# Expert layers of a mixture block: second layer with rows on partitions, copies and turned rows ahead in each step

## The chip, the cores and the metric

The kernel runs on one core of one Trainium2 chip. The metric is the device time of one execution in microseconds (us), the median of several. A result within about half a per cent of the time before can't be told from no change.

## What is computed

A block on 16 x 512 rows of 128 numbers: causal attention with 16 heads behind a layer norm, a residual, and then a feed-forward part, again with layer norms and a residual. In the feed-forward part every row goes through one shared expert and through the two of twelve routed experts that score highest for it. The change lies in the routed experts alone:

```
logits = (xf @ Wr + br) / TAU
top_val, top_idx = top_k(logits, 2)
top_w = softmax(top_val)
h = einsum('nd,edh->enh', xf, We1) + be1[:, None, :]
act = _geglu(h)
yE = einsum('enh,ehd->end', act, We2) + be2[:, None, :]
yr = einsum('end,ne->nd', yE, w)
```

Here xf has 8192 rows of 128, We1 is 128 x 768 for each expert, We2 is 384 x 128, geglu(a, g) is a * gelu(g), and w holds the softmax weights of the two picked experts.

## The kernel before

Attention comes first, then a stage with the shared expert in which each row is also scored and scattered, by GpSimd's indirect DMAs, into a table in device memory ordered by expert (`xs_dram`). Then comes the stage of the routed experts, and last a stage that picks each row's two results up again, adds them and normalises.

The routed stage has `ROUTED` = 76 steps, written once for each engine as `expert_tile(ns, n)` and run by `expert_steps`: 8 steps unrolled, 48 in a hardware loop with 8 in its body, the rest unrolled. Steps 0 to 62 take 256 rows of one expert (`PAIRED`, two halves of 128), the last 13 take 128. Which expert a step has is known only at run time (`etile`), so its weights are copied by a loaded index into a fixed place with two buffers: ScalarE copies the first layer (`w1_cur`, line 1012), VectorE the second (`w2_cur`, line 1841).

There is no scheduler. Each engine's own program sets its order, and semaphores tie the engines together. In step n before the change:

- SyncE loads the rows and the bias columns (`be_cur`) of step n+3 (lines 582, 584).
- TensorE runs the first layer of step n (lines 1404, 1405: three chunks, gate and value, weights stationary, 256 rows moving), turns the rows of step n+1 (line 1392, one transpose for each half), runs the second layer of step n-1 (line 1416: three matmuls, weights stationary, so that features lie on partitions), and turns the second layer of step n-2 back (line 1424, one transpose for each half).
- ScalarE takes the gelu of each chunk (line 1024), with the copy of step n+1's weights behind the first of them, copies the turned rows of n+1 (line 1016), and adds the second bias to the second layer of n-1 (line 1034).
- VectorE works out where each row's result goes and its weight (`routed_as`, lines 1817 to 1826), forms the hidden layer (line 1837), copies the second weights, and multiplies the turned result of step n-2 by the weights (line 1849).
- GpSimd scatters that result to `ys_dram` (line 806), one indirect DMA for each half.

The places and weights of the results are kept in rings of four, so that line 1821 waits until the scatter of four steps earlier has landed. All of this is in 32-bit floats, and a matmul of the program is two matmul records with a weight load each in the trace.

```
h = slice(0, halves(ns))
second = xs[:, ring, h, SECOND_E]
...
if ns >= 4:
    wait_apart(dve, s_yst[ns % 2], stored(ns - 4, n - 4), s_passed)
dve.tensor_tensor(place_cur[:, ring, h], xs[:, ring, h, PLACE], second, ALU.add)
```

Of the kernel before, what the change touches and what calls it, by code (L numbers as in the profile page):

```python
# [5 lines left out]
ALU = mybir.AluOpType  # L6
# [6 lines left out]
P = 128  # L13
# [46 lines left out]
YT_BANK, Y_BANK = 6, 7  # L60
# [106 lines left out]
def build(nc, a, out):  # L167
    with ExitStack() as ctx:
# [51 lines left out]
        yT = v_flat[:, 1024:2048].rearrange("p (a t) -> p a t", a=2)  # L220
# [36 lines left out]
        be_rows = sb("be_rows", [E * 7, P])  # L257
        beT = sb("beT", [P, E, 8])
        be_cur = sb("be_cur", [P, 8, 8])
# [6 lines left out]
        xsT, ysT = (quad_area[:, at:at + 2 * RT].rearrange("p (a t) -> p a t", a=2) for at in (2048, 3072))  # L266
        ys = quad_area[:, 4096:4096 + 2 * RT].rearrange("p (a h c) -> p a h c", a=2, h=2)
        w1_cur = quad_area[:, 6 * 1024 - 4 * HR:].rearrange("p (a x) -> p a x", a=2)
        w2_cur = outT_area[:, 0:2 * HR].rearrange("p (a x) -> p a x", a=2)
        w_proj = sb("w_proj", [P, C])  # L270
# [30 lines left out]
        place_cur = sb("place_cur", [P, 4, 2], I32)  # L301
        weight_cur = sb("weight_cur", [P, 4, 2])
        weight_other = sb("weight_other", [P, 4, 2])
# [14 lines left out]
        beT_dram = nc.dram_tensor("beT_dram", [E, P, 8], F32).ap()  # L318
# [37 lines left out]
        s_hide = sem("expert_hidden_ready"); s_w1c = sem("w1_cur_ready"); s_w2c = sem("w2_cur_ready"); s_yeT = sem("expert_yT_done"); s_yeTsb = sem("expert_yT_ready")  # L356
        s_ye = sem("expert_y_done"); s_yesb = sem("expert_y_ready"); s_yst = [sem(f"ys_stored{n}") for n in range(2)]
# [101 lines left out]
        def _(sp):  # L459
# [4 lines left out]
            for n in (2, 3, 4):  # L464
# [7 lines left out]
                (be_rows[0:6 * E], a["L0_ffn_be1"].rearrange("e (k p) -> (e k) p", p=P)),  # L472
                (be_rows[6 * E:7 * E], a["L0_ffn_be2"])]
# [96 lines left out]

            sp.wait_ge(s_beTsb, 1)
# [61 lines left out]
        def _(pool):  # L633
# [166 lines left out]
            def expert_tile(ns, n):  # L800
                if 0 <= ns - 2:
                    pool.wait_ge(s_wt, 5 * n - 8)
                    wait_apart(pool, s_yesb, n - 1, s_passed)
                    for h in range(halves(ns - 2)):
                        at = bass.IndirectOffsetOnAxis(ap=place_cur[:, (ns - 2) % 4, h:h + 1], axis=0)
# [20 lines left out]
        def _(act):  # L826
# [118 lines left out]
            act.wait_ge(s_w2, 176)  # L945
# [57 lines left out]
            act.activation(beT[:, :, 7], iota_f[:, ROUTED:ROUTED + E], ACT.Copy)  # L1003
            act.activation(beT[:, :, 6], ps[:, BE_TURN, 6 * E:7 * E], ACT.Copy).then_inc(s_beTsb, 1)
# [3 lines left out]
            act.wait_ge(s_we, 16 * 2 * E)  # L1008

            def copy_w1(ns, n):  # L1010
                e = act.value_load(etile[0:1, bass.ds(n, 1)], min_val=0, max_val=E - 1)
# [25 lines left out]
            copy_w1(0, 0)  # L1037
# [16 lines left out]
        def _(pe):  # L1054
# [186 lines left out]
            def step(gs, g):  # L1241
# [4 lines left out]
                for at, (kind, n) in enumerate(items(gs)):  # L1246
# [26 lines left out]
                    if (kind, n) == ("exp", 3) and gs == TAIL:  # L1273
                        pe.wait_ge(s_w2, 176)
# [32 lines left out]
            pe.transpose(ps[:, BE_TURN, 0:7 * E], be_rows[:], ident[0:7 * E, 0:7 * E]).then_inc(s_beT, 1)  # L1307
# [87 lines left out]
            def expert_tile(ns, n):  # L1395
                if ns < ROUTED:
# [10 lines left out]
                if ns + 1 < ROUTED:  # L1407
# [503 lines left out]
```

## Time and profile before

| | before |
|---|---|
| runs, us | 1181.59, 1185.63, 1186.27 |
| median, us | 1185.63 |
| the profiled execution: its own time, us | 1182.42 |
| its span, first to last instruction, us | 1180.7 |
| TensorE busy, share of the span | 86% |
| VectorE busy | 70% |
| ScalarE busy | 63% |
| GpSimd busy | 54% |
| mean DMA rate, GB/s | 91 |
| mean granted TensorE clock, share of full | 0.962 |

The span is 1.7 us shorter than the execution's own time. Busy shares are means over stages with different limits, so what a change to one stage is worth has to be read in that stage. TensorE's busy time is modelled at its ends: whether it runs without a gap is seen better from the distance between the starts of its instructions. In the rows a line number is that of the code above; tiles that share memory have one name (`quad_area` holds the hidden layer, the first layer's weights, the turned rows and the results, `outT_area` the second layer's weights, `ps` is PSUM, `row_area` the loaded rows).

### The profile page before, as it was taken

The page shows a single profiled execution, that of the slowest core. Times are in us where ns is not written, and L with a number is a line of the kernel's source. Part 1 is how long each engine was busy: PE and PEld are TensorE (multiplying, and loading weights), DVE is VectorE, ACT ScalarE, POOL GpSimd, SP SyncE. Part 2 cuts the span into 40 slices and gives each one's busy share as a digit, 9 for nine tenths or more (in the row PEclk, how much of TensorE's full clock was granted, in tenths as well). Part 3 has the DMA queues.
Part 4 walks back from the last instruction along what each step waited for, and adds up shares of the span by engine and source line. Part 5 has one row for each costly group of instructions (what it writes and reads, how often), then busy time and mean ns, then how long its engine had stood idle before and what let it go on. Part 6 is the DMA issues. An engine that isn't in the chain of part 4 may idle for free. (4 is left out here: it accounts for less than half of the span.)

```text
span 1180.7 us, 31510 instructions
## 1 busy us (share of the span) xinstructions
PE 1019.0 (86%) x8446; PEld 608.8 (52%) x8446; DVE 830.3 (70%) x2411; ACT 742.6 (63%) x1311; POOL 632.6 (54%) x1195
## 2 busy tenths in 40 slices
PE   4488888988888898987788998866999999999875
PEld 3453333333333333333345665535888888888732
DVE  5677887778777877777779998433666666666637
ACT  4577777777777767775655666414666666666616
POOL 4236666666666666664423777771444444444344
PEclk9899999999999999998996999878999999999988
DMA  8313333333332333333243111112222222221166
GB/s 217 94 47 93 99 96 103 95 100 87 97 108 86 99 95 99 100 99 111 71 150 115 54 54 57 54 60 68 61 64 64 64 58 63 62 65 54 43 224 210
DMA packets 135606, 107.47 MB, mean 91 GB/s; under 512 B 32203, under 2 KB 127874, under 8 KB 135538
## 3 DMA queue, kind: packets, MB, share of 16 engines
q1 hardware_dynamic: 124722, 87.45, 26.3%
q0 software_dynamic: 8544, 17.78, 4.2%
q10 hardware_dynamic: 2272, 1.45, 0.4%
q8 instruction: 28, 0.46, 0.2%
q14 instruction: 40, 0.33, 0.1%
HBM read 55.96 MB, written 50.69 MB: 90 GB/s over the span
## 5 line engine op out<-in xcount | busy, mean ns | idle before, releaser
L1542 DVE TENSOR_REDUCE maxima<-ps 128x8 f32<-128x1024 f32 x320 | 381.2, 1220 | 119.4 <-PE ps L1164 107.3
L916 ACT ACTIVATE pT_area<-ps 128x1024 f32<-128x1024 f32 x320 | 327.1, 1024 | 138.0 <-PE ps L1196 136.8
L704 POOL TENSOR_SCALAR_AFFINE_SELECT pT_area<-pT_area 128x256 f32<-128x256 f32 (+1 forms) x448 | 190.3, 439 | 103.7 <-ACT pT_area L916 103.2
L806 POOL DMA_INDIRECT ys_dram<-quad_area,place_cur x139 | 133.0, 957 | 192.6 <-issue 135.7
L1237 PE MATMUL ps<-pT_area,quad_area 128*32 128x512 f32 (+3 forms) x2048 | 190.7, 446 | 0.0
L796 POOL DMA_INDIRECT xs_dram<-quad_area,idx_cur x128 | 123.1, 962 | 74.9 <-issue 73.6
L1196 PE MATMUL ps<-quad_area 64*128 64x512 bf16 (+3 forms) x1024 | 125.5, 302 | 39.4 <-DVE maxima L1542 37.9
L1404 PE MATMUL ps<-quad_area 128*128 128x256 f32 (+1 forms) x456 | 130.0, 367 | 6.3 <-issue 4.5
L1405 PE MATMUL ps<-quad_area 128*128 128x256 f32 (+1 forms) x456 | 128.5, 364 | 0.0
L1164 PE MATMUL ps<-quad_area 61*128 61x128 bf16 (+2 forms) x1792 | 126.2, 242 | 0.0
L1024 ACT ACTIVATE xnT<-ps,be_cur 128x256 f32<-128x256 f32 (+1 forms) x228 | 94.4, 447 | 47.6 <-PE ps L1405 47.3
L1837 DVE SCALAR_TENSOR_TENSOR quad_area<-ps,be_cur,xnT 128x256 f32<-128x256 f32 (+1 forms) x228 | 97.1, 457 | 37.4 <-ACT xnT L1024 35.1
L1164 PEld LDWEIGHTS ps<-quad_area 61*128 61x128 bf16 x1792 | 65.1, 95 | 79.3 <-issue 67.0
L1416 PE MATMUL ps<-quad_area,outT_area 128*128 128x256 f32 (+1 forms) x456 | 103.0, 362 | 0.9 <-DVE outT_area L1841 0.9
L1405 PEld LDWEIGHTS ps<-quad_area 128*128 128x128 f32 x456 | 84.4, 192 | 9.8
L1404 PEld LDWEIGHTS ps<-quad_area 128*128 128x128 f32 x456 | 79.5, 192 | 16.2 <-ACT quad_area L1012 5.7
L1196 PEld LDWEIGHTS ps<-quad_area 64*128 64x128 bf16 x1024 | 39.9, 94 | 83.6 <-DVE maxima L1542 67.3
L1416 PEld LDWEIGHTS ps<-quad_area,outT_area 128*128 128x128 f32 x456 | 76.8, 191 | 7.6 <-DVE outT_area L1841 1.1
L1012 ACT ACTIVATE quad_area<-pT_area 128x768 f32 x76 | 64.1, 843 | 17.8 <-issue 17.7
L1237 PEld LDWEIGHTS ps<-pT_area,quad_area 128*32 128x32 f32 x2048 | 40.9, 108 | 57.9 <-issue 51.8
L1173 PE MATMUL ps<-mask_of,mask_to 64*128 64x256 bf16 x512 | 50.8, 275 | 19.6 <-DMA quad_area<-qk_dram 6.9
L1034 ACT ACTIVATE quad_area<-ps,be_cur 128x256 f32<-128x256 f32 (+1 forms) x76 | 34.7, 456 | 45.1 <-PE ps L1416 44.9
(237 smaller groups left out, 1523.1 us busy)
## 6 DMA issues: line engine op xcount, KB each, us to landing
qk_dram<-split_area SPq DMA_DIRECT2D x192, 128.0 KB, 2.3
quad_area<-qk_dram SPq DMA_DIRECT2D x256, 96.0 KB, 2.3
row_area<-xs_dram SPq DMA_DIRECT2D x63, 132.0 KB
pT_area<-ys_dram SPq DMA_DIRECT2D x16, 512.0 KB, 5.0
pT_area<-in_L_ffn_We SPq DMA_DIRECT2D x12, 384.0 KB, 7.0
out_dram<-pT_area SPq DMA_DIRECT2D x7, 512.0 KB, 2.9
xs_dram<-row_area SPq DMA_DIRECT2D x5, 528.0 KB, 4.2
split_area<-in_L_ffn_We SPq DMA_DIRECT2D x12, 192.0 KB, 3.6
```

Of the source, the lines that this page charges most:

```text
L704: return pool.affine_select(out=blocks, in_=blocks, compare_op=ALU.is_ge, fill=0.0, base=0, pattern=[[0, count], [1, P]], channel_multipli ...
L796: pool.indirect_dma_start(xs_dram, at, rows_cur[:, b % DEPTH, t, :], None).then_inc(s_scat[par], 16)
L806: pool.indirect_dma_start(ys_dram, at, ys[:, ns % 2, h, :], None).then_inc(s_yst[ns % 2], 16)
L916: act.activation(pT[:, gs % 2, n, :], ps[:, bank:bank + 2, :].rearrange("p a b -> p (a b)"), ACT.Exp).then_inc(s_exp, 1)
L1164: return pe.matmul(ps[:, bank + rg, at:at + keys], rows(2 * rg + head, 0, qt * P, qt * P + P, slot, ROWS - 3), rows(2 * rg + head, 1, firs ...
L1196: last = pe.matmul(ps[:, bank + rg, at:at + w], rows(2 * rg + head, 1, kb * P, kb * P + P, slot, ROWS), rows(2 * rg + head, 0, kb * P, T, ...
L1237: last = pe.matmul(ps[32 * i:32 * i + 32, bank, kb * P:T], v_cur[:, slot, kb, i, :], pT[:, buf, n, 512 * rg + at:512 * rg + at + w], start ...
L1404: pe.matmul(ps[:, ring, 0:w], w1_cur[:, par, HR + k * P:HR + (k + 1) * P], xsT[:, par, 0:w], start=True, stop=True)
L1405: pe.matmul(ps[:, ring, RT:RT + w], w1_cur[:, par, k * P:(k + 1) * P], xsT[:, par, 0:w], start=True, stop=True).then_inc(s_he, 1)
L1416: last = pe.matmul(ps[:, YT_BANK, 0:w], w2_cur[:, par, k * P:(k + 1) * P], hidT[:, par, k, 0:w], start=(k == 0), stop=(k == CHUNKS - 1))
L1542: dve.tensor_reduce(to, ps[:, bank:bank + 2, :].rearrange("p a (j k) -> p a j k", k=P), AX, ALU.max).then_inc(s_mxf, 1)
L1837: dve.scalar_tensor_tensor(out=hidT[:, par, k, 0:w], in0=ps[:, ring, RT:RT + w], scalar=be_cur[:, ns % 8, k:k + 1], in1=gelE[:, ring, 0:w] ...
```

## The change

- The second layer is computed the other way round: the hidden layer is stationary and the weights move, for each half and chunk one matmul of 128 columns. Rows then lie on partitions and nothing is turned back. The two result banks alternate (`Y_BANKS`).
- The second bias is now a row that is the same on all partitions: all twelve are loaded once into `be2_all`, VectorE copies the step's into `be2_cur`, adds it to the result out of PSUM, and multiplies in place by the weights (`weigh`). ScalarE's pass with the bias goes. The columns kept for the first bias shrink from 8 to 7.
- VectorE's copy of the second weights, with the new bias row, comes first in its step (`copy_second`).
- TensorE turns the rows of step n+1 first in step n, and ScalarE copies them first.
- ScalarE reads the expert's number at the start of the step.
- `routed_as` compares and combines in one operation, takes four operations in place of five, and runs for step n+1 at the end of step n. Places and weights are in rings of eight.

Core of the diff:

```diff
@@ SyncE
+            sp.dma_start(be2_all, a["L0_ffn_be2"].rearrange("(o e) c -> o (e c)", o=1).broadcast_to([P, E * C])).then_inc(s_we, 16)
...
-                        wait_apart(sp, s_wt, 5 * n, s_passed)
+                        wait_apart(sp, s_wt, 4 * n, s_passed)
@@ ScalarE, expert_tile
+                if ns + 1 < ROUTED:
+                    e = expert_of(n + 1)
+                    copy_xsT(ns + 1, n + 1)
                 if ns < ROUTED:
...
                         if k == 0 and ns + 1 < ROUTED:
-                            copy_w1(ns + 1, n + 1)
-                if ns + 1 < ROUTED:
-                    copy_xsT(ns + 1, n + 1)
-                if 0 <= ns - 1 < ROUTED:
-
-                    act.wait_ge(s_yeT, n)
-                    w = width(ns - 1)
-                    act.activation(ysT[:, (ns - 1) % 2, 0:w], ps[:, YT_BANK, 0:w], ACT.Identity,
-                                   bias=be_cur[:, (ns - 1) % 8, 6:7]).then_inc(s_yeTsb, 1)
+                            copy_w1(ns + 1, e)
@@ TensorE, expert_tile
+                if ns + 1 < ROUTED:
+                    turn_rows(ns + 1, n + 1)
                 if ns < ROUTED:
...
-                if ns + 1 < ROUTED:
-                    turn_rows(ns + 1, n + 1)
                 if 0 <= ns - 1 < ROUTED:
...
                     pe.wait_ge(s_w2c, n)
-                    ge(pe, s_yeTsb, n - 1)
+                    ge(pe, s_yeb, n - 2)
                     for k in range(CHUNKS):
                         pe.wait_ge(s_hide, CHUNKS * (n - 1) + k + 1)
-                        last = pe.matmul(ps[:, YT_BANK, 0:w], w2_cur[:, par, k * P:(k + 1) * P], hidT[:, par, k, 0:w],
-                                         start=(k == 0), stop=(k == CHUNKS - 1))
-                    last.then_inc(s_yeT, 1)
-                if 0 <= ns - 2 < ROUTED:
-
-                    pe.wait_ge(s_yeTsb, n - 1)
-                    ge(pe, s_yesb, n - 2)
-                    for h in range(halves(ns - 2)):
-                        last = pe.transpose(ps[:, Y_BANK, h * P:(h + 1) * P], ysT[:, ns % 2, h * P:(h + 1) * P], ident[:])
+                        for h in range(halves(ns - 1)):
+                            last = pe.matmul(ps[:, Y_BANKS[par], h * C:(h + 1) * C], hidT[:, par, k, h * P:(h + 1) * P],
+                                             w2_cur[:, par, k * C:(k + 1) * C], start=(k == 0 and h == 0),
+                                             stop=(k == CHUNKS - 1 and h == halves(ns - 1) - 1))
                     last.then_inc(s_ye, 1)
@@ VectorE, routed_as
-                dve.tensor_scalar(second, second, be_cur[:, ns % 8, 7:8], None, ALU.is_equal).then_inc(s_wt, 1)
-                wait_apart(dve, s_wt, 5 * n + 1, s_passed)
-                if ns >= 4:
-                    wait_apart(dve, s_yst[ns % 2], stored(ns - 4, n - 4), s_passed)
...
+                if ns >= 8:
+                    wait_apart(dve, s_yst[ns % 2], stored(ns - 8, n - 8), s_passed)
+                dve.scalar_tensor_tensor(out=place_cur[:, kept, h], in0=second_e, scalar=expert, in1=xs[:, ring, h, PLACE],
+                                         op0=ALU.is_equal, op1=ALU.add).then_inc(s_wt, 1)
...
@@ VectorE
+            def copy_second(ns, n):
+
+                ge(dve, s_ye, n - 1)
+                e = dve.value_load(etile[0:1, bass.ds(n, 1)], min_val=0, max_val=E - 1)
+                dve.tensor_copy(w2_cur[:, ns % 2, :], we2[:, bass.ds(e * HR, HR)]).then_inc(s_w2c, 1)
+                dve.tensor_copy(be2_cur[:, ns % 4, :], be2_all[:, bass.ds(e * C, C)]).then_inc(s_b2c, 1)
...
             def expert_tile(ns, n):
                 if ns < ROUTED:
                     par, w = ns % 2, width(ns)
-                    routed_as(ns, n)
+                    copy_second(ns, n)
                     for k in range(CHUNKS):
...
                 if 0 <= ns - 2:
...
+                    weigh(ns - 2, n - 2)
+                if ns + 1 < ROUTED:
+                    routed_as(ns + 1, n + 1)
+
+            def weigh(ns, n):
...
+                dve.wait_ge(s_ye, n + 1)
+                wait_apart(dve, s_b2c, n + 1, s_passed)
+                wait_apart(dve, s_wt, 4 * n + 4, s_passed)
+                if ns >= 2:
+                    dve.wait_ge(s_yst[par], stored(ns - 2, n - 2))
+                dve.tensor_tensor(to, ps[:, Y_BANKS[par], 0:C * h].rearrange("p (h c) -> p h c", h=h), bias, ALU.add).then_inc(s_yeb, 1)
+                wait_apart(dve, s_yeb, n + 1, s_passed)
+                dve.tensor_tensor(to, to, w.rearrange("p (h o) -> p h o", o=1).broadcast_to([P, h, C]), ALU.mult).then_inc(s_yesb, 1)
```

How the order moves, first on TensorE, in one of the unrolled steps of 256 rows. The rows of the kernel before, from the start of a step:

```order
L1404 MATMUL ps<-quad_area 128x256
L1405 MATMUL ps<-quad_area 128x256
L1404 MATMUL ps<-quad_area 128x256
L1405 MATMUL ps<-quad_area 128x256
L1404 MATMUL ps<-quad_area 128x256
L1405 MATMUL ps<-quad_area 128x256
L1392 MATMUL ps<-ident,row_area 128x128 x2
L1416 MATMUL ps<-quad_area,outT_area 128x256 x3
L1424 MATMUL ps<-ident,quad_area 128x128 x2
```

and of the changed one:

```order
L1391 MATMUL ps<-ident,row_area 128x128 x2
L1405 MATMUL ps<-quad_area 128x256
L1406 MATMUL ps<-quad_area 128x256
L1405 MATMUL ps<-quad_area 128x256
L1406 MATMUL ps<-quad_area 128x256
L1405 MATMUL ps<-quad_area 128x256
L1406 MATMUL ps<-quad_area 128x256
L1416 MATMUL ps<-outT_area,quad_area 128x128 x6
```

The turning of the next rows (line 1392, now 1391) has moved from behind the first layer to its front, the second layer is six matmuls of 128 columns where it was three of 256, and the two transposes of line 1424 are gone.

On VectorE, the same steps. Before, from the last product of the hidden layer (line 1837) to the next step's:

```order
L1837 SCALAR_TENSOR_TENSOR quad_area<-ps,be_cur,xnT 128x256 x3
L1840 TENSOR_LOAD split_area
L1840 ISA x2
L1841 ISA
L1841 COPY outT_area<-split_area 128x384
L1849 TENSOR_TENSOR quad_area<-ps,weight_cur 128x256
L1817 TENSOR_SCALAR row_area<-row_area,be_cur 128x2
L1821 TENSOR_TENSOR place_cur<-row_area 128x2
L1822 TENSOR_TENSOR weight_cur<-row_area 128x2
L1823 SCALAR_TENSOR_TENSOR weight_other<-row_area 128x2
L1826 TENSOR_TENSOR weight_cur<-weight_cur,weight_other 128x2
```

and now:

```order
L1837 SCALAR_TENSOR_TENSOR quad_area<-ps,be_cur,xnT 128x256 x3
L1854 TENSOR_TENSOR quad_area<-ps,quad_area 128x256
L1856 TENSOR_TENSOR quad_area<-quad_area,weight_cur 128x256
L1814 SCALAR_TENSOR_TENSOR place_cur<-row_area,be_cur 128x2
L1816 SCALAR_TENSOR_TENSOR weight_cur<-row_area,be_cur 128x2
L1818 SCALAR_TENSOR_TENSOR weight_other<-row_area,be_cur 128x2
L1821 TENSOR_TENSOR weight_cur<-weight_cur,weight_other 128x2
L1826 TENSOR_LOAD split_area
L1826 ISA x2
L1827 ISA
L1827 COPY outT_area<-split_area 128x384
L1828 ISA
```

The copy of the second weights has moved behind the placing, so that it leads the next step (a copy of the bias row, line 1828, follows it). The result's bias and weight are two operations (1854, 1856) where they were one (1849), and the comparison of line 1817 is gone.

## Rows read from the trace of the kernel before

**Rows 1.** Busy time by stretch: engine busy (x instructions), clock, DMA share, GB/s.

```profile
880.00:920.00 40.00, 40.00 (x205) 34.88 (x204) 25.95 (x95) 25.93 (x56) 18.00 (x19) 1.00 0.22 61
```

**Rows 2.** Timeline of TensorE, one step of 256 rows: start us, us, instruction.

```profile
904.42 0.38 PE L1424 MATMUL ps<-ident,quad_area 128*128 128x128 f32 x2
...
907.45 1.46 PE L1416 MATMUL ps<-quad_area,outT_area 128*128 128x256 f32 x6
...
908.74 0.38 PE L1424 MATMUL ps<-ident,quad_area 128*128 128x128 f32 x2
...
908.96 0.60 PE L1404 MATMUL ps<-quad_area 128*128 128x256 f32 x2
```

**Rows 3.** Timeline, a step of 128 rows, TensorE and ScalarE.

```profile
1111.58 0.30 PEld L1404 LDWEIGHTS ps<-quad_area 128*128 128x128 f32 x2 [0.72 <-ACT quad_area L1012]
...
1112.34 0.37 ACT L1024 ACTIVATE xnT<-ps,be_cur 128x128 f32<-128x128 f32 x1 [0.56 <-PE ps L1405]
...
1112.97 0.84 ACT L1012 ACTIVATE quad_area<-pT_area 128x768 f32 x1 [0.27 <-issue]
...
1113.14 0.83 PE L1416 MATMUL ps<-quad_area,outT_area 128*128 128x128 f32 x6
...
1113.81 0.27 PE L1424 MATMUL ps<-ident,quad_area 128*128 128x128 f32 x1
...
1114.22 0.27 ACT L1016 ACTIVATE quad_area<-ps 128x128 f32<-128x128 f32 x1
...
1114.56 0.30 PEld L1404 LDWEIGHTS ps<-quad_area 128*128 128x128 f32 x2 [0.72 <-ACT quad_area L1012]
```

**Rows 4.** Timeline of VectorE, one step of 256 rows.

```profile
905.04 0.42 DVE L1849 TENSOR_TENSOR quad_area<-ps,weight_cur 128x256 f32<-128x256 f32 x1
...
905.38 0.22 DVE L1817 TENSOR_SCALAR row_area<-row_area,be_cur 128x2 f32<-128x2 f32 x1
...
906.16 0.16 DVE L1821 TENSOR_TENSOR place_cur<-row_area 128x2 int32<-128x2 f32 x1 [0.56 <-DMA ys_dram<-quad_area,place_cur]
...
906.36 0.15 DVE L1823 SCALAR_TENSOR_TENSOR weight_other<-row_area 128x2 f32<-128x2 f32 x1
...
906.65 0.16 DVE L1826 TENSOR_TENSOR weight_cur<-weight_cur,weight_other 128x2 f32<-128x2 f32 x1
...
907.65 0.88 DVE L1837 SCALAR_TENSOR_TENSOR quad_area<-ps,be_cur,xnT 128x256 f32<-128x256 f32 x2 [0.32 <-ACT xnT L1024]
...
908.86 0.36 DVE L1841 COPY outT_area<-split_area 128x384 f32 x1 [0.33 <-issue]
```

**Rows 5.** Timeline of VectorE, a step of 128 rows.

```profile
1112.12 0.36 DVE L1841 COPY outT_area<-split_area 128x384 f32 x1 [0.39 <-issue]
...
1112.40 0.28 DVE L1849 TENSOR_TENSOR quad_area<-ps,weight_cur 128x128 f32<-128x128 f32 x1
...
1113.84 0.87 DVE L1837 SCALAR_TENSOR_TENSOR quad_area<-ps,be_cur,xnT 128x128 f32<-128x128 f32 x3
```

**Rows 6.** The chain of waits at the stage's start: start us, us, what.

```profile
805.27 1.85 DMA be_cur<-beT_dram
```

**Rows 7.** Timeline at the stage's start, SyncE's second bias load and TensorE's second step.

```profile
806.96 0.34 SPq L584 DMA_DIRECT2D be_cur<-beT_dram  x1
...
813.89 0.30 PEld L1404 LDWEIGHTS ps<-quad_area 128*128 128x128 f32 x2 [0.92 <-issue]
```

**Rows 8.** Timeline of SyncE, the loads of the experts' first weights.

```profile
611.54 7.33 SPq L569 DMA_DIRECT2D pT_area<-in_L_ffn_We  x12
```

**Rows 9.** Timeline of VectorE, the last result of the stage.

```profile
1123.97 0.29 DVE L1849 TENSOR_TENSOR quad_area<-ps,weight_cur 128x128 f32<-128x128 f32 x1 [1.66 <-DMA ys_dram<-quad_area,place_cur]
```

**Rows 10.** One line's instructions, the copy of the second weights: ns min/median/max.

```profile
L1841 DVE COPY outT_area<-split_area x76: 348/360/516, 814.6 to 1120.4; 128x384 f32 x76
```

**Rows 11.** Costliest groups, the scatter of results: busy us, mean ns, idle before.

```profile
L806 POOL DMA_INDIRECT ys_dram<-quad_area,place_cur x139 | 133.0, 957 | 192.6 <-issue 135.7
```

**Rows 12.** One line's instructions, the second layer's weight loads: ns min/median/max.

```profile
L1416 PEld LDWEIGHTS ps<-quad_area,outT_area x456: 187/191/193, 816.7 to 1121.3; 128*128 128x128 f32 x152
```

More of the change, by code:

```diff
@@ L59 @@
 XS_BANKS = (4, 5)
-YT_BANK, Y_BANK = 6, 7
+Y_BANKS = (6, 7)
 PICK_STEPS, BOTH_STEP, PLACE_STEPS = 13, 12, 10
@@ L265, in build @@
         hidT = quad_area[:, 0:2 * CHUNKS * RT].rearrange("p (a k t) -> p a k t", a=2, k=CHUNKS)
-        xsT, ysT = (quad_area[:, at:at + 2 * RT].rearrange("p (a t) -> p a t", a=2) for at in (2048, 3072))
+        xsT = quad_area[:, 2048:2048 + 2 * RT].rearrange("p (a t) -> p a t", a=2)
         ys = quad_area[:, 4096:4096 + 2 * RT].rearrange("p (a h c) -> p a h c", a=2, h=2)
@@ L355, in build @@
         s_xsT = sem("xsT_done"); s_xsTsb = sem("xsT_ready"); s_he = sem("expert_h_done"); s_ge = sem("expert_gelu_ready")
-        s_hide = sem("expert_hidden_ready"); s_w1c = sem("w1_cur_ready"); s_w2c = sem("w2_cur_ready"); s_yeT = sem("expert_yT_done"); s_yeTsb = sem("expert_yT_ready")
-        s_ye = sem("expert_y_done"); s_yesb = sem("expert_y_ready"); s_yst = [sem(f"ys_stored{n}") for n in range(2)]
+        s_hide = sem("expert_hidden_ready"); s_w1c = sem("w1_cur_ready"); s_w2c = sem("w2_cur_ready"); s_b2c = sem("b2_cur_ready")
+        s_ye = sem("expert_y_done"); s_yeb = sem("expert_y_with_bias"); s_yesb = sem("expert_y_ready"); s_yst = [sem(f"ys_stored{n}") for n in range(2)]
         s_wt = sem("weight_steps"); s_added = sem("picked_added"); s_sum = sem("routed_sums"); s_shift = sem("shift_ready"); s_normal = sem("normalised"); s_pick = [sem(f"rows_picked{n}") for n in range(3)]
@@ L943, in _ @@
             quad_steps(act, step)
-            act.wait_ge(s_w2, 176)
+            act.wait_ge(s_w2, 160)
             act.wait_ge(s_vcur, QUADS)
@@ L1306, in _ @@
             pe.wait_ge(s_exp, UNITS * QUADS)
-            pe.transpose(ps[:, BE_TURN, 0:7 * E], be_rows[:], ident[0:7 * E, 0:7 * E]).then_inc(s_beT, 1)
+            pe.transpose(ps[:, BE_TURN, 0:6 * E], be_rows[:], ident[0:6 * E, 0:6 * E]).then_inc(s_beT, 1)
             def shared(ns, n):
@@ L1813, in routed_as @@
                 ring, h = ns % 4, slice(0, halves(ns))
-                to, other = weight_cur[:, ring, h], weight_other[:, ring, h]
-                second = xs[:, ring, h, SECOND_E]
+                kept = ns % 8
+                to, other = weight_cur[:, kept, h], weight_other[:, kept, h]
+                second_e, expert = xs[:, ring, h, SECOND_E], be_cur[:, ns % 8, 6:7]
                 dve.wait_ge(s_xs[ring], 32 * (n // 4 + 1) if isinstance(n, int) else 8 * (n - ring) + 32)
-                dve.tensor_scalar(second, second, be_cur[:, ns % 8, 7:8], None, ALU.is_equal).then_inc(s_wt, 1)
@@ L1818, in routed_as @@
-                wait_apart(dve, s_wt, 5 * n + 1, s_passed)
-                if ns >= 4:
-                    wait_apart(dve, s_yst[ns % 2], stored(ns - 4, n - 4), s_passed)
-                dve.tensor_tensor(place_cur[:, ring, h], xs[:, ring, h, PLACE], second, ALU.add).then_inc(s_wt, 1)
-                dve.tensor_tensor(to, xs[:, ring, h, SECOND_W], second, ALU.mult).then_inc(s_wt, 1)
-                dve.scalar_tensor_tensor(out=other, in0=second, scalar=0.0, in1=xs[:, ring, h, FIRST_W],
+                if ns >= 8:
+                    wait_apart(dve, s_yst[ns % 2], stored(ns - 8, n - 8), s_passed)
@@ L1824, in routed_as @@
+                dve.scalar_tensor_tensor(out=place_cur[:, kept, h], in0=second_e, scalar=expert, in1=xs[:, ring, h, PLACE],
+                                         op0=ALU.is_equal, op1=ALU.add).then_inc(s_wt, 1)
+                dve.scalar_tensor_tensor(out=to, in0=second_e, scalar=expert, in1=xs[:, ring, h, SECOND_W],
                                          op0=ALU.is_equal, op1=ALU.mult).then_inc(s_wt, 1)
-                wait_apart(dve, s_wt, 5 * n + 4, s_passed)
+                dve.scalar_tensor_tensor(out=other, in0=second_e, scalar=expert, in1=xs[:, ring, h, FIRST_W],
+                                         op0=ALU.not_equal, op1=ALU.mult).then_inc(s_wt, 1)
@@ L1854, in _ @@
+            dve.wait_ge(s_we, 16 * (2 * E + 1))
             for par in range(2):
                 dve.wait_ge(s_scat[par], 8 * R * B)
+            routed_as(0, 0)
             expert_steps(dve, expert_tile)
```

61 lines of the change are left out of this document (26 added, 35 removed).

## The prediction

> **What bounds the kernel now.** The change touches only the stage of the routed experts, so I read the busy time by stretch first. In a stretch of steps of 256 rows TensorE is busy for all of its 40 us at full clock, VectorE and ScalarE for 26 each, GpSimd for 18 [rows 1]. Since a busy TensorE need not be a full one, the timeline comes next. From one pair of back transposes to the next is 908.74 - 904.42 = 4.32 us, one step; the second layer starts at 907.45, the transposes follow 1.29 later, and the next first layer another 0.22 later [rows 2]. No idle note stands on any of these rows: in these steps TensorE's own instructions are the length of a step, and what the others do is hidden.
>
> In the steps of 128 rows it is otherwise. A step is 1114.56 - 1111.58 = 2.98 us, and at its start TensorE waits 0.72 us for ScalarE [rows 3]. The row names the weight copy, which began at 1112.97 and took 0.84, so it was long done; what came last is the copy of the turned rows, 1114.22 to 1114.49. ScalarE's chain of gelu (1112.34), weight copy, two more gelus and that copy is what these steps wait for.
>
> **The change part by part.** *Back transposes.* Gone: -0.22 us in each step of 256 rows.
>
> *Second layer.* Three matmuls of 256 columns become six of 128; each is two records with a weight load each, so 6 streams of 256 become 12 of 128, each behind a load of its own. The trace has that shape: in the steps of 128 rows six such records lie between 1113.14 and 1113.81, 0.112 us each [rows 3]. Twelve make 1.34 against 1.29, +0.05. A bound from the same rows: from the step's first load to the second layer is 1.56 us, less one transpose of 0.11 leaves 0.121 for each of 12 records even with the restart after the wait in it; by that 1.45, +0.16. A step becomes 4.32 - 0.22 + 0.05 = 4.15 us.
>
> The first three of the 63 steps fill the pipeline, 60 are left: 60 x 0.17 = **-10.2 us**, with 60 x 0.06 = -3.6 at the bound.
>
> *Turning first.* The two transposes of step n+1 only change places with the first layer. They need rows loaded three steps ahead, and the first layer gets its turned rows a whole step early. The one place where this costs is step 0: the first bias load lands 1.85 us after its issue [rows 6], the second is issued at 806.96 [rows 7], so the second rows are there at 808.8, up to 1.6 after the first. Against it stands the 0.92 us that TensorE waits before step 1 now [rows 7], which goes. I take 0, bounds -0.9 and +1.6.
>
> *ScalarE.* It loses the bias pass and works under TensorE in these steps, 26 of 40 us [rows 1]: nothing. Uncovered, its shorter list would still be a gain.
>
> *VectorE, 256 rows.* This is the cover on which everything rests, so its new list is summed by start-to-start distances. Reading the expert's number 0.33 [rows 4]; second weights, 0.28 to the next start [rows 5]; bias row, no row has this size: between the 0.15 of two elements and the 0.36 of 384 [rows 4], I take 0.20, as a third of the way; three products at 0.44, 1.32; the addition out of PSUM like line 1849, 0.42, and 0.14 until a dependent operation starts (906.51 to 906.65), 0.56; the multiplication, where no row has this shape with both inputs in SBUF, at 1849's 0.34 to the next start; four placing operations, 0.20 from the first to the third, 0.29 to the fourth and its 0.16, 0.65 [rows 4]. Together 3.68 us, under TensorE's 4.15 by 0.47. It may start the next step up to that much late without TensorE noticing, because the second layer of a step is wanted one step later. Line 1817 and the 0.56 us wait for the scatter [rows 4] go; that wait was hidden too, and rings of eight move it four steps away. What is late next is the addition, which waits for a scatter of two steps earlier: with two steps of 4 us between them it has landed.
>
> *VectorE, 128 rows.* The same list with rows of 128: 0.39 + 0.28 + 0.20, three products 0.87, addition 0.28 + 0.14, multiplication 0.20 (0.28 less the overlap of 0.08 seen on line 1849) [rows 5], placing 0.65 [rows 4]: 3.01 us. So ScalarE's chain, which the early copies cut, is replaced by VectorE at about the old 2.98. I take **0** for the 13 steps. If the overlaps are better, down to 2.6, this is -5; at 3.3, +4.
>
> *Queues.* SyncE's loads wait for the placing of n-1, which now ends earlier. GpSimd's scatter waits for a result that is 0.4 us later in a step in which GpSimd idles half the time [rows 1]. The load of all bias rows, 0.8 MB, follows the weight loads that are issued from 611.5 to 618.9 [rows 8], and the first step is at 807: nothing. Without that cover it would be a sixth of the 12 weight loads' 4.7 MB and at most 2 us.
>
> *The end.* The last result waits 1.66 us for the scatter before the last but one [rows 9]. That still holds, and behind it there are now an addition and a multiplication: +0.28 + 0.14 = **+0.5 us** rounded.
>
> **Sum:** -10.2 + 0 + 0 + 0.5 = -9.7. The profiled execution took 1182.42 us, which gives 1172.7. It ran 3.2 us under the median of the runs; from the median, 1185.63 - 9.7 = 1175.9, and I forecast 1175.5, since the 128-row steps err rather to the good side (the 0.87 holds one overlap that I counted as time).
>
> **The rivals.** *A, the gain is nearly given back.* Matmuls at the bound of 0.121 and steps of 128 rows at 3.3: -3.6 + 4 + 0.5 = +0.9 with the start at 0, and about -2 with one of the two only half true: 1184. For it: both are read from one place each. Against it: 0.112 is measured on the very shape, without a wait before it.
>
> *B, slower: VectorE becomes the bound and GpSimd holds it up.* The new copy of the bias row and the multiplication both work from SBUF to SBUF while GpSimd writes its scatters, 957 ns each [rows 11], two in a step. One of them held for one scatter makes the list 3.68 + 0.96 = 4.64, 0.32 over today's step: +19 us, 1205. It decides from 0.47 added in each step; the time is above the old one from 0.64. Against it: the copy of the second weights is of this kind and ran 76 times between 348 and 516 ns [rows 10], so 0.16 us at the worst. The Trainium skill (SBUF — State Buffer, "SBUF: two separate sides") says that VectorE and GpSimd share a pair of ports as an exclusive lock, taken by VectorE's copies in a two-port mode and, against a GpSimd instruction that reads, by operations with two SBUF inputs. By that rule both added operations could wait; the 516 ns is the most that the trace shows of it for a copy, and the two-input form is not in it at this size.
>
> *C, slower: the weight loads are not hidden.* If each of the 12 loads held TensorE for its own 191 ns [rows 12] the second layer took 2.29 us, the step 4.32 - 0.22 + 1.00 = 5.10: +47 us, 1232. Against it: a load and its matmul together take 0.112 [rows 3]. The Trainium skill (TensorE: Matmul & The Clock Gate, "The mechanism" of its part on packing) says that a weight load overlaps a running matmul only where it goes to other row groups, which full 128-row loads never do. By that rule this is the outcome; the trace disagrees, with 0.112 where load and stream apart would be more.
>
> *D, the steps of 128 rows fall to TensorE's pace.* Then 12 + 1 + 6 records at 0.112 are 2.1 us and 13 x 0.88 = 11 us more are won: 1164. It needs VectorE's list 0.9 shorter than I sum it.
>
> **How the numbers follow.** Forecast 0.73, A 0.13, B 0.06, C 0.02, D 0.06. About 0.5% (5.9 us) is what a measurement of this kernel can tell from no change. The forecast's own range, -17 (start -0.9, steps of 128 rows -5, steps of 256 at 0.109) to -6, lies nearly all beyond it, and D does: faster 0.78 with a little of the forecast taken off. A is the same, 0.14. B and C are slower, 0.08. The range for 8 in 10 leaves out B, C and most of D: 1166 to 1184.
>
> **What would show it.** Right: TensorE's step of 4.1 to 4.2 us with no idle note, the second layer at 1.34 and no transposes behind it; VectorE's list under 4 us; steps of 128 rows near 3 with the product or the placing waited for, not ScalarE. Wrong: idle notes on TensorE's first or second layer that name VectorE (B), records of line 1416 over 0.12 apart (A, C), a multiplication or a bias copy far over 0.42 us (B).

## The result and the profile after

The changed kernel takes 1181.60 us (median of 16 runs, 1176.54 to 1185.76) against 1185.66 for the kernel before (16 runs beside it). The ratio is 0.9965, with a 95% interval from 0.9953 to 0.9977: 4.1 us less, inside the range, under half of the 10 us that were forecast, and within the half a per cent that counts as no change here. The profiled execution took 1181.37 us, with a span of 1179.6.

The forecast's main term came in whole, and most of it was lost again in the 13 steps of 128 rows. First the busy time by stretch of the changed kernel, which answers to [rows 1], with the same columns:

```profile
880.00:920.00 40.00, 40.00 (x255) 37.06 (x254) 30.29 (x107) 22.98 (x48) 18.15 (x19) 1.00 0.24 68
```

TensorE is busy throughout, as before; VectorE has 4.3 us more, ScalarE 3.0 less. One step of 256 rows in the timeline of TensorE answers to [rows 2]:

```profile
902.05 0.60 PE L1405 MATMUL ps<-quad_area 128*128 128x256 f32 x2
...
904.64 1.50 PE L1416 MATMUL ps<-outT_area,quad_area 128*128 128x128 f32 x12
905.98 0.38 PE L1391 MATMUL ps<-ident,row_area 128*128 128x128 f32 x2
906.20 0.60 PE L1405 MATMUL ps<-quad_area 128*128 128x256 f32 x2
```

The step is 906.20 - 902.05 = 4.15 us; twelve second-layer records take 905.98 - 904.64 = 1.34. Both are the forecast's values, and no idle note stands here.

The timeline of VectorE in the same steps answers to [rows 4]:

```profile
883.94 0.51 DVE L1827 COPY outT_area<-split_area 128x384 f32 x1 [0.69 <-issue]
...
904.50 0.48 DVE L1827 COPY outT_area<-split_area 128x384 f32 x1 [0.70 <-issue]
...
908.60 0.48 DVE L1827 COPY outT_area<-split_area 128x384 f32 x1 [0.71 <-issue]
...
913.29 0.36 DVE L1827 COPY outT_area<-split_area 128x384 f32 x1 [1.16 <-issue]
917.28 0.50 DVE L1827 COPY outT_area<-split_area 128x384 f32 x1 [0.70 <-issue]
```

The list comes round in 908.60 - 904.50 = 4.10 us, not in 3.68, and once in eight steps, where the loop turns, the idle time is 1.16 instead of 0.70. Eight steps take 917.28 - 883.94 = 33.34, 4.168 each, against TensorE's 4.148: VectorE falls behind, by 0.16 us in eight steps, some 1.2 in 60. No idle note of TensorE shows it in these steps: VectorE's copies are wanted a step later.

What the idle time is, the chain of waits tells in the same place (start, us, what; DVEq is VectorE's sequencer):

```profile
907.73 0.10 DVE weight_cur L1821
907.87 0.31 DVEq L1826
908.22 0.19 DVEq L1826
...
908.60 0.10 DVE outT_area L1827
```

Line 1826 reads the expert's number, by which the copy is addressed. From the start of the reading to the copy it is 0.73 us, in which VectorE computes nothing.

In the steps of 128 rows this list is on the path. Timeline of VectorE, one such step, which answers to [rows 5]:

```profile
1109.73 0.60 DVE L1827 COPY outT_area<-split_area 128x384 f32 x1 [0.60 <-PE ps L1416]
1110.25 0.21 DVE L1828 COPY quad_area<-v_all 128x128 f32 x1
1110.38 0.85 DVE L1837 SCALAR_TENSOR_TENSOR quad_area<-ps,be_cur,xnT 128x128 f32<-128x128 f32 x3
1111.16 0.27 DVE L1854 TENSOR_TENSOR quad_area<-ps,quad_area 128x128 f32<-128x128 f32 x1
1111.58 0.29 DVE L1856 TENSOR_TENSOR quad_area<-quad_area,weight_cur 128x128 f32<-128x128 f32 x1
1111.79 0.21 DVE L1814 SCALAR_TENSOR_TENSOR place_cur<-row_area,be_cur 128x1 int32<-128x1 f32 x1
...
1112.41 0.16 DVE L1821 TENSOR_TENSOR weight_cur<-weight_cur,weight_other 128x1 f32<-128x1 f32 x1
```

and of the others that stand against it there (TensorE's loads, GpSimd), which answer to [rows 3]:

```profile
1107.33 0.30 PEld L1405 LDWEIGHTS ps<-quad_area 128*128 128x128 f32 x2 [1.24 <-DVE quad_area L1837]
...
1109.21 0.96 POOL L809 DMA_INDIRECT ys_dram<-quad_area,place_cur  x1 [2.48 <-DVE weight_cur L1821]
...
1110.77 0.30 PEld L1405 LDWEIGHTS ps<-quad_area 128*128 128x128 f32 x2 [1.25 <-DVE quad_area L1837]
```

A step is 1110.77 - 1107.33 = 3.44 us, against 2.98 [rows 3]. TensorE waits 1.25 us for a product of VectorE's (line 1837), no longer for ScalarE. And the weight copy takes 0.60 instead of 0.36: GpSimd's scatter began 0.52 before it and ended at 1110.17, and the copy ended 0.16 later. Over all 76 steps the copy reads, in the view of one line (minimum, median, maximum, ns), where [rows 10] have 348/360/516:

```profile
L1827 DVE COPY outT_area<-split_area x76: 359/492/608, 808.9 to 1116.7; 128x384 f32 x76
```

Start and end, from the timelines, answer to [rows 7] and [rows 9]:

```profile
808.86 0.29 PEld L1391 LDWEIGHTS ps<-ident,row_area 128*128 128x128 f32 x2 [1.31 <-DMA be_cur<-beT_dram]
...
823.12 0.30 PEld L1405 LDWEIGHTS ps<-quad_area 128*128 128x128 f32 x2
...
1071.81 0.30 PEld L1405 LDWEIGHTS ps<-quad_area 128*128 128x128 f32 x2
...
1112.33 0.30 PEld L1405 LDWEIGHTS ps<-quad_area 128*128 128x128 f32 x2
...
1118.54 1.42 PE L1416 MATMUL ps<-outT_area,quad_area 128*128 128x128 f32 x6 [2.37 <-DVE quad_area L1854]
...
1121.90 0.29 DVE L1854 TENSOR_TENSOR quad_area<-ps,quad_area 128x128 f32<-128x128 f32 x1 [2.30 <-DMA ys_dram<-quad_area,place_cur]
...
1125.69 4.19 SPq L614 DMA_DIRECT2D pT_area<-ys_dram  x6
```

Five more rows of the kernel before give the same places there (TensorE's first layer in step 3, in the first step of 128 rows and in the last step, the last second layer, and the first pick of finished results, with which the stage ends):

```profile
822.32 0.30 PEld L1404 LDWEIGHTS ps<-quad_area 128*128 128x128 f32 x2
...
1081.81 0.30 PEld L1404 LDWEIGHTS ps<-quad_area 128*128 128x128 f32 x2
...
1117.53 0.30 PEld L1404 LDWEIGHTS ps<-quad_area 128*128 128x128 f32 x2 [0.72 <-ACT quad_area L1012]
...
1120.80 0.94 PE L1416 MATMUL ps<-quad_area,outT_area 128*128 128x128 f32 x6 [0.88 <-DVE outT_area L1841]
...
1127.33 2.70 SPq L611 DMA_DIRECT2D pT_area<-ys_dram  x5
```

The gain can be followed as a lead of the changed kernel over the one before. In step 3 TensorE's first layer starts 823.12 - 822.32 = 0.8 us later than before. In the first step of 128 rows it starts 1081.81 - 1071.81 = 10.0 earlier, so the 60 steps between gave 10.8 us. In the last of all steps the lead is 1117.53 - 1112.33 = 5.2; at the last second layer 1120.80 - 1118.54 = 2.3; at the first pick 1127.33 - 1125.69 = 1.6. So 7.7 of the 10.0 us go between the first step of 128 rows and the last second layer.

The two profiled executions differ by 1.1 us, the medians by 4.1. Where the other 3 us lie no trace shows. Two things at the start of the stage differ between the executions. ScalarE's first weight copy, with which the stage begins, lies between 800.5 and 806.2 us over the nine kernels of this document. And TensorE's granted clock comes back at different times: TensorE stands idle for some 8.5 us before the stage, and the clock is at 0.50 (1.2 GHz) when it goes on. In the kernel before it was back at 1.00 (2.4 GHz) at 811.9 us; in the changed one it stayed at 0.50 until 815.0. The same window of the kernel before, the changed kernel and e2_no_bias below (busy time, clock, DMA share, GB/s):

```profile
812.00:814.00 2.00, 1.29 (x8) 0.93 (x6) 0.94 (x2) 1.26 (x4) 0.00 (x0) 1.00 0.14 26
812.00:814.00 2.00, 2.00 (x6) 1.60 (x5) 0.78 (x2) 0.98 (x2) 0.00 (x0) 0.50 0.16 27
812.00:814.00 2.00, 2.00 (x12) 1.72 (x12) 1.09 (x4) 1.37 (x4) 0.00 (x0) 1.00 0.28 67
```

### The profile page after: what moved, and what is told of

It reads as the page before. It is cut to its first block and busy times, and to the rows that moved or that the text cites. A ratio compares the mean times of both kernels' runs of the same rounds, so it can differ in the third digit from the quotient of the medians.

```text
span 1179.6 us, 31950 instructions
## 1 busy us (share of the span) xinstructions
PE 1009.0 (86%) x8685; PEld 612.6 (52%) x8685; DVE 861.0 (73%) x2487; ACT 718.9 (61%) x1234; POOL 635.3 (54%) x1195
## 5 line engine op out<-in xcount | busy, mean ns | idle before, releaser
L1031 ACT ACTIVATE xnT<-ps,be_cur 128x256 f32<-128x256 f32 (+1 forms) x228 | 103.4, 454 | 55.2 <-PE ps L1406 54.3
L1416 PE MATMUL ps<-outT_area,quad_area 128*128 128x128 f32 x834 | 106.0, 276 | 2.4 <-DVE quad_area L1854 2.4
L1416 PEld LDWEIGHTS ps<-outT_area,quad_area 128*128 128x128 f32 x834 | 104.4, 192 | 5.7 <-issue 2.5
L1837 DVE SCALAR_TENSOR_TENSOR quad_area<-ps,be_cur,xnT 128x256 f32<-128x256 f32 (+1 forms) x228 | 90.9, 449 | 5.7 <-ACT xnT L1031 5.4
L1827 DVE COPY outT_area<-split_area 128x384 f32 x76 | 37.5, 494 | 54.4 <-issue 47.6
L1020 ACT ACTIVATE quad_area<-ps 128x256 f32<-128x256 f32 (+1 forms) x76 | 27.8, 366 | 76.9 <-PE ps L1391 76.4
```

The costliest lines, as they stand in the source:

```text
L1416: last = pe.matmul(ps[:, Y_BANKS[par], h * C:(h + 1) * C], hidT[:, par, k, h * P:(h + 1) * P], w2_cur[:, par, k * C:(k + 1) * C], start=(k ...
L1837: dve.scalar_tensor_tensor(out=hidT[:, par, k, 0:w], in0=ps[:, ring, RT:RT + w], scalar=be_cur[:, ns % 8, k:k + 1], in1=gelE[:, ring, 0:w] ...
```

## The experiments

Theories, with the names that the expectations use. LIST: a step of 128 rows takes what VectorE's list takes. RING: the copy waits for its target, the second weights' buffer of two steps before, as the idle note "PE ps L1416" says. SHARED: the copy is long because GpSimd's scatter runs (APART: it isn't). NUMBER: it is the reading of the number that is dear at its new place. TURN: TensorE's and ScalarE's new order costs the time. Steps of 256 rows are means of 57, steps of 128 rows of 9, from one to the next of ScalarE's weight copies; the kernel before took 1184.84 us (median) beside e1 to e4, 1184.86 beside e5 to e7, and 1185.66 beside the changed kernel.

| kernel | us | ratio to before [95%] | 256 rows | 128 rows | weight copy, 128 rows |
|---|---|---|---|---|---|
| before | 1184.84 | 1 | 4.33 | 2.98 | 0.36 |
| changed | 1181.60 | 0.9965 [0.9953, 0.9977] | 4.15 | 3.51 | 0.55 |
| e1_w2_four | 1181.32 | 0.9972 [0.9957, 0.9987] | 4.15 | 3.51 | 0.55 |
| e2_no_bias | 1172.21 | 0.9908 [0.9884, 0.9933] | 4.15 | 2.97 | 0.60 |
| e3_scatter_after | 1181.94 | 0.9978 [0.9963, 0.9993] | 4.15 | 3.43 | 0.37 |
| e4_number_early | 1169.99 | 0.9886 [0.9862, 0.9910] | 4.15 | 2.62 | 0.36 |
| e5_copy_back | 1175.20 | 0.9908 [0.9879, 0.9937] | 4.15 | 2.74 | 0.46 |
| e6_before_early | 1183.89 | 0.9995 [0.9977, 1.0013] | 4.32 | 2.86 | 0.36 |
| e7_all | 1165.37 | 0.9843 [0.9818, 0.9869] | 4.15 | 2.42 | 0.38 |

**e1_w2_four: the copies in a ring of four.**

```
-  w2_cur[:, ns % 2, :]                 ge(dve, s_ye, n - 1)
+  w2_at[ns % 4]  (four buffers)        ge(dve, s_ye, n - 3)
```

> The changed kernel's steps of 256 rows take 4.15 us as forecast, but its steps of 128 rows take 3.44 us where 2.98 stood before. Two theories for the 3.44. LIST: VectorE's own operations of a step, with the reading of the expert's number and a prolonged copy of the second weights, add up to it. RING: a closed loop sets it: first product of the hidden layer, rest of the first layer, second layer, VectorE's wait until that has left the buffer of second weights (two buffers), number, copy, next product. Here the second weights have four buffers, so that the wait is for a step two further back. RING expects 128-row steps of 3.1 us or less and some 4 us off the total; LIST expects 3.3 to 3.45 and at most 1.5 us off the total. Both expect 4.15 us for 256 rows.

Time and steps stay. Timeline of VectorE in this kernel:

```profile
1110.10 0.60 DVE L1828 COPY outT_area<-split_area 128x384 f32 x1 [0.60 <-PE ps L1416]
```

The note is the same 0.60 <-PE ps L1416, though the second layer that it waits for is now that of two steps earlier. RING falls: the note names the last event that the trace can see, and the time belongs to something else.

**e2_no_bias: a shorter list.** The second bias is left out.

```
-  tensor_tensor(to, ps[...], bias, ALU.add)
-  tensor_tensor(to, to, w, ALU.mult)
+  tensor_tensor(to, ps[...], w, ALU.mult)
```

> Leaves out the addition of the experts' second bias: one multiplication out of PSUM into the result, as before the change. The addition takes 0.42 us from its start to the multiplication's in the 128-row steps and isn't part of the loop through the second layer. LIST expects the 128-row steps to fall by 0.4, to 3.0 to 3.05 us, some 5 us off the total. RING expects 3.4 to 3.44 and less than 1 us. Both expect 4.15 us in the 256-row steps.

From the products' end to the placing there is now one operation. Two copies that follow each other (timeline of VectorE):

```profile
1092.65 0.60 DVE L1827 COPY outT_area<-split_area 128x384 f32 x1 [0.60 <-PE ps L1416]
...
1095.66 0.60 DVE L1827 COPY outT_area<-split_area 128x384 f32 x1 [0.60 <-PE ps L1416]
```

A step is 3.01, 0.43 less: what the operation took in the list (0.42 from L1854 to L1856). LIST holds for the steps, and what is taken out of VectorE's list counts in full there. The total is a miss: 9.4 us less than the changed kernel, where some 5 were expected. In the two traces the stage, from the first weight copy to the first pick, is 8.9 shorter: 5.6 in the steps of 128 rows, 1.9 at the end, where the addition is gone as well, and 1.4 at the start, where the clock came back earlier.

**e3_scatter_after: the scatter is held until the next step's copies are done.**

```
   pool: before the scatter of step n-2
+  wait_apart(pool, s_b2c, n + 2)
```

> GpSimd's scatter of a result waits until the next step's copies of second weights and bias row are done. In the changed kernel the copy of the second weights ends 0.15 us after the scatter that runs beside it and takes 0.48 us (256 rows) or 0.60 us (128 rows); before, 0.36. SHARED (copy and scatter exclude each other for a while): every copy takes 0.36 us, and the 128-row steps fall by 0.2 to 3.2 us, if the copy is on their path, 2 to 3 us off the total. APART (the copy is longer for another reason): copies stay at 0.48 and 0.60, steps at 3.44.

The one-line view of the copy in this kernel, and two of VectorE's rows:

```profile
L1828 DVE COPY outT_area<-split_area x76: 359/360/455, 806.4 to 1113.1; 128x384 f32 x76
...
1093.48 0.36 DVE L1828 COPY outT_area<-split_area 128x384 f32 x1 [0.60 <-issue]
...
1096.69 0.36 DVE L1828 COPY outT_area<-split_area 128x384 f32 x1 [0.60 <-PE ps L1417]
```

SHARED holds for the copy: the median is back at 360 ns, and steps like this one take 3.21, 0.23 less. But only six of twelve do; the others take 3.5 to 3.64, and the time is that of the changed kernel, where 2 to 3 us less were expected. Part of what the held scatter makes late can be read: in two of the long steps the addition waits 0.25 and 0.34 us for a scatter, and at the end of the stage 3.44, where it waits 2.30 in the changed kernel. The rest was not settled.

**e4_number_early: the number for the next step is read right behind the three products.**

```
   (behind the three hidden products of step n)
+  number(n + 1)      # value_load, kept in a register for step n + 1
   (addition, multiplication, placing)
   copy_second: e = the number read a step ago
```

> VectorE reads the next step's expert number right behind the three products instead of at the head of the step, except where the hardware loop begins and ends. NUMBER: the reading takes some 0.7 to 0.8 us from the operation before it and is hidden only behind operations already given to the engine, so that now 0.6 to 0.7 us stand open where the old order left 0.33; here the idle time before the copy falls below 0.3 us in 7 of 8 steps and the 128-row steps fall to 2.9 to 3.1 us, 4 to 6 us off the total. If the idle time is instead the wait for the second layer, it stays at 0.6 and the steps at 3.4.

Timeline of VectorE and GpSimd in this kernel:

```profile
1091.68 0.16 DVE L1821 TENSOR_TENSOR weight_cur<-weight_cur,weight_other 128x1 f32<-128x1 f32 x1
1091.82 0.36 DVE L1834 COPY outT_area<-split_area 128x384 f32 x1
...
1091.93 1.09 POOL L809 DMA_INDIRECT ys_dram<-quad_area,place_cur  x1 [1.50 <-DVE weight_cur L1821]
...
1094.41 0.36 DVE L1834 COPY outT_area<-split_area 128x384 f32 x1
```

No idle time is left: 0.14 from the placing to the copy instead of 0.77, and a step of 2.59. Without the idle time the copy starts ahead of the scatter, so it is short as well; now the scatter takes 1.09 instead of 0.96. The saving per step, 3.44 - 2.59 = 0.85, is about 0.63 of reading and 0.24 of copy. One moved line is worth 11.6 us against the changed kernel. NUMBER holds, at about twice the 4 to 6 us that were expected, since the copy got shorter with it; the steps were expected at 2.9 to 3.1.

**e5_copy_back: copies and reading moved back behind the products, all else as changed.**

```
-  copy_second(ns, n)                   (ahead of the three products)
   three hidden products
+  copy_second(ns, n)
   addition, multiplication, placing
```

> The changed kernel with VectorE's copies of the second layer (and the reading of the number ahead of them) moved back behind the three hidden products, where they stood before; TensorE and ScalarE stay as changed. NUMBER and SHARED together: the number is again read behind long operations that are already given out, and the copy begins about 1 us later in the step, behind GpSimd's scatter. The copy takes 0.36 us, the idle time before it is 0.4 us or less, a 128-row step takes 2.9 to 3.05 us instead of 3.44 to 3.5, the 256-row step stays at 4.15, and the time falls by 5 to 6 us against the changed kernel, to about 1175 to 1177 us. TURN (the longer 128-row steps come from TensorE's and ScalarE's new order and not from VectorE's list): the 128-row step stays at 3.4 or more, and the time at 1181 to 1182.

Timeline of VectorE and GpSimd in this kernel:

```profile
1102.26 0.96 POOL L809 DMA_INDIRECT ys_dram<-quad_area,place_cur  x1 [1.70 <-DVE weight_cur L1821]
...
1102.88 0.50 DVE L1827 COPY outT_area<-split_area 128x384 f32 x1
```

NUMBER holds, TURN falls: the idle time is gone, and 1175.2 us is the time forecast for the whole change. Two misses: the step is 2.56 to 3.05, mean 2.74, mostly less than I gave; and the copy still meets the scatter, which now starts 0.62 before it (copy end 1103.38, scatter end 1103.22, again 0.16 apart). Putting the reading and the copies first in the step, part of the change, costs some 6 us by itself, by the medians.

**e6_before_early: the kernel before, with the turning first alone.** TensorE turns rows ahead of the first layer; ScalarE copies them and reads its number at the step's head; the second layer and VectorE's list are the old ones.

```
   pe, act: at the head of step n
+  turn_rows(n + 1)      copy_xsT(n + 1), number for n + 1
   first layer
-  turn_rows(n + 1)      copy_xsT(n + 1)
```

> The kernel before with one part of the change alone: TensorE turns the rows ahead of the first layer, ScalarE copies them and reads its number at the step's head; VectorE's list, the second layer and its copies are those of before. LIST: the 256-row step stays at 4.33 us, since the same transposes and products are issued, and the 128-row step is set by what VectorE's old list takes, 2.75 to 2.95 us against 2.98; the time is 0 to 3 us below that of the kernel before. TURN (turning first is what costs the 128-row steps): 128-row steps of 3.2 us or more, and a time above that of the kernel before by 3 us or more. If turning first costs at the start of the experts' stage, the copy of the first layer's weights for step 3 comes 0.6 us later than in the kernel before, as it does in the changed one.

No difference in time. ScalarE's chain is out of the 128-row steps, but they run unevenly, from 2.32 to 4.1 us. The view of waits from 1080 to 1115 (us in total, times, longest) names what takes its place:

```profile
DVE place_cur L1824 <- DMA ys_dram<-quad_area,place_cur: 7.7, 10, 1.9
```

That is the old ring of four for the places, and the changed kernel has rings of eight: no such note stands on the placing in its steps of 128 rows. That turning first gains together with them was not tried by itself.

**e7_all: a version that goes on from e4.** VectorE adds right behind its copies, ScalarE multiplies by the weights, results lie in four buffers, and step 0 turns its rows behind the first layer.

```
   dve: copies; then
+  add(ns - 2); three products; number(n + 1); placing
   act: at the end of its step
+  activation(to, to, Copy, scale=weight_cur[...])
-  ys[:, ns % 2]       turn_rows(ns + 1) first, for all ns
+  ys_at[ns % 4]       turn_rows(ns + 1) first, for ns > 0
```

> The changed kernel with VectorE's list cut short in four ways: the number read right behind the three products; the addition right behind the copies; the multiplication by the weights given to ScalarE; results in four buffers with a semaphore each, so that no scatter of two steps before is waited for. Step 0 turns its rows behind the first layer. LIST: VectorE's list in a 128-row step falls from 2.6 us (number early) by the 0.4 us of the multiplication and what follows it to 2.1 to 2.3 us, about TensorE's own 2.1, so that TensorE is the bound in both kinds of step; the 256-row step stays at 4.15; the time is 1163 to 1167 us. If the scatter is the bound of the short steps (0.96 to 1.09 us of GpSimd and its transfer), they stay at 2.6 and the time at 1168 to 1170. If step 0's turning is what cost 0.6 us at the start, the copy of the first layer's weights for step 3 comes back to the time of before (819.8 instead of 820.5 us into the span).

The fastest: 1165.37 us, 19.5 below the kernel before. Timeline of VectorE and GpSimd, first in a step of 256 rows, then in one of 128, and the busy time by stretch over these last steps:

```profile
904.61 0.96 POOL L809 DMA_INDIRECT ys_dram<-quad_area,place_cur  x1 [1.93 <-issue]
904.94 0.36 DVE L1846 COPY outT_area<-split_area 128x384 f32 x1
...
1083.74 0.36 DVE L1846 COPY outT_area<-split_area 128x384 f32 x1
...
1086.01 0.36 DVE L1846 COPY outT_area<-split_area 128x384 f32 x1
...
1087.74 0.22 DVE L1826 SCALAR_TENSOR_TENSOR place_cur<-row_area,be_cur 128x1 int32<-128x1 f32 x1 [0.26 <-DMA ys_dram<-quad_area,place_cur]
...
1072.00:1096.00 24.00, 23.62 (x196) 22.22 (x195) 20.64 (x97) 21.42 (x61) 11.73 (x13) 1.00 0.23 63
```

The list without a wait is 1086.01 - 1083.74 = 2.27 us, as expected, but every other step has up to 0.27 more ahead of the placing; the mean of 2.4 misses the expected 2.1 to 2.3. Whether that wait is for the scatter that the note names was not tried. TensorE is busy for 23.62 of 24 us.

The weight copy at 904.94 begins 0.33 us into a scatter and is not held: it takes its 0.36 and ends before it. The bias copy, which starts 0.28 behind it, is held (0.37, and 0.21 to 0.23 away from a scatter).

The start is not settled by this kernel. From the first weight copy to that of step 3 it takes 16.5 us, against 16.7 before, 17.3 in the changed kernel and 17.2 in e6, as if turning first in step 0 had cost the 0.6. But e1 and e2 turn first in step 0 too and take 16.5 and 16.0. What goes with these times is the granted clock: it left 0.50 some 4.6 to 5.7 us after TensorE's first turning in the kernel before, e1, e2 and e7, and 7.4 to 7.7 us after it in the changed kernel, e3, e4, e5 and e6, which take 17.2 to 17.4. Whether turning first makes the late return more likely is open: five of the seven kernels with it have it, neither of the two without it.

## Why the prediction was wrong

**What was right.** "A step becomes 4.32 - 0.22 + 0.05 = 4.15 us": measured 4.148, and twelve records in 1.34. Rival C is refuted: loads of 192 ns stay hidden under streams 0.112 apart. The 60 steps gave 10.8 us, against the forecast's 10.2. The direction was right, by the interval, and so was what bounds the 128-row steps: "ScalarE's chain, which the early copies cut, is replaced by VectorE".

**The step that failed** is the part "VectorE, 128 rows", with its sum of 3.01 and its term of 0. The list took 3.44, and against 2.98 the 13 steps cost 7.7 us in the profiled execution, to the last second layer: 12 step distances at 0.4 are 4.8, and in the last step, where the second layer waits 2.37 us for VectorE's addition, it is 2.9. For that last step the prediction had no term. The whole is nearly twice the upper bound of +4. Rival A had these steps at 3.3; they went beyond it, while its other half, records 0.121 apart, did not come. Piece by piece, start to start:

| piece | predicted | measured |
|---|---|---|
| reading the number (idle before the copy) | 0.39 | 0.60 |
| weight copy | 0.28 | 0.52 |
| bias copy | 0.20 | 0.13 |
| three products | 0.87 | 0.78 |
| addition | 0.42 | 0.42 |
| multiplication | 0.20 | 0.21 |
| placing | 0.65 | 0.78 |
| sum | 3.01 | 3.44 |

*The reading was priced by what it left visible.* The 0.39 of [rows 5] is the rest that the products in front of it, 0.87 long, did not cover. The reading takes 0.73 from its start to the copy's, and it starts while the instruction ahead of it still runs: at 907.87, where line 1821 ends at 907.89. Behind that operation of 0.16 nearly all of it shows; behind the products (e4, e5) none does. The Trainium skill (DMA: Bandwidth & Descriptors, "Latency and other measured facts") gives about 600 ns as the floor of a `tensor_load`, without naming an engine. The trace does not agree: the record of that name, with which line 1826 begins, takes 0.31 here, and 0.73 is the way from its start to the copy.

*The copy was priced without its neighbour.* In the old order a scatter held it once in 76 times, which is the 516 ns of [rows 10]; at the head of the step one holds it 62 times in 76. That is rival B's mechanism, which I placed on the two added operations and took as unlikely. It struck the one operation that I had cleared, and the price was 0.11 to 0.25 a time. The Trainium skill (SBUF — State Buffer, "SBUF: two separate sides") says that whichever starts first holds the shared ports for its whole instruction. The traces agree only in part. Over the nine kernels, 94 weight copies that began up to 0.50 us into a scatter took 0.36 and ended before it, as the one at 904.94 in e7 did; 238 that began 0.50 to 0.74 into it took up to 0.61 and ended 0.15 to 0.17 after it. So what the copy pays hangs on when in the scatter it comes, and the place at the head of the step put it 0.5 to 0.65 behind the scatter's start. The two-input multiplication, which rival B feared for as well, was not held: in e3_scatter_after it began 0.58 and 0.62 us into a scatter and took its usual 0.43 and 0.42.

*The same two errors stand in "VectorE, 256 rows"*, where I summed 3.68 and counted 0.47 of room. The list took 4.10, and 4.168 with the loop's turn, which I had left out. It was over TensorE's 4.148, so the sign "VectorE's list under 4 us" failed too. That the gain came all the same was luck: it lived on VectorE's lead of a step. Whether a longer run of such steps would use that up was not tried.

**The smaller terms.** *Turning first*: taken as 0, and in this pair of traces 0.6 was lost up to ScalarE's weight copy for step 3; TensorE's first layer of step 3 is 0.8 late, with the 0.1 by which the stage began later. Both parts of the term came as I had them: TensorE goes on at 808.86, where I had 808.8, and the wait of 0.92 before step 1 [rows 7] is gone. What took the gain back is the clock, which I had no term for: step 0's first layer ran at 0.50 to its end, where in the kernel before it had risen to 1.00 within it. *The end*: predicted +0.5, measured 2.26 - 1.64 = 0.6. In sum: -10.8 + 0.8 + 7.7 + 0.6 = -1.7, the 1.6 of the first pick but for rounding.

## What to carry to other kernels

Before you move an operation that needs a run-time number, look up how long the reading lasts in the sequencer's own rows, and what covers it now; the idle note shows only the uncovered rest. When an operation changes place, ask anew which engine runs beside it: a duration read at the old place holds only with the old neighbour. And compare a list that is to hide under another engine with its loop turn included, over a whole turn: 0.02 us a step too much shows only after many.

## What was not expected of the hardware

- A VectorE copy and a GpSimd scatter delay each other, but not over the scatter's whole 0.96 us: a weight copy that begins in its first 0.50 us takes 0.36 and ends before it, one that begins 0.50 to 0.74 into it ends 0.15 to 0.17 after it (0.38 to 0.61 long). A scatter that begins 0.1 us behind such a copy takes 1.09.
- Reading one number for an address takes VectorE's sequencer 0.73 us up to the copy that uses it, and one line's place decided over 11.6 us of the whole.
- The start of the stage took 16.0 to 17.4 us, as TensorE's granted clock left 0.50 between 4.6 and 7.7 us after its first turning; e1 and the changed kernel, with the same order at the start, took 16.5 and 17.3.
- An idle note can name an event that has nothing to do with the idle time: "PE ps L1416" stayed when that wait was moved back by two steps.
